# Routed expert rows: slots found by one-hot matmuls, rows gathered tile by tile, results added in DRAM

## The edit

Positions become slot tables without any scatter. Per chunk of ten (node tile, choice) pairs VectorE builds one-hot factors of the position within a slot tile and of the slot tile's number, times four f16 values (node tile, node row + 1, two parts of the weight); TensorE sums their products into a table, from which each slot's node, destination and weight are read. The normalized rows are stored once, in node order, to `x3rows`; the nodes themselves are stored to `ysum`. In the expert loop GpSimd gathers each tile's rows from `x3rows` by an indirect DMA, and adds each tile's weighted results into `ysum` by an indirect DMA that accumulates, one waiting for the one before. `xe` and `ys` have two buffers. At the end one DMA copies `ysum` to the output in DRAM.

```diff
     table = nc.dram_tensor("h_table", (T * P, D), F32).ap()
 
-    slots = nc.dram_tensor("slot_rows", (W * P, D + 1), F32).ap()
-
-    yrows = nc.dram_tensor("expert_rows", (TOPK * T * P + TOPK * P, D), F32).ap()
+    x3rows = nc.dram_tensor("x3_rows", (T * P, D), F32).ap()
+
+    ysum = nc.dram_tensor("y_sum", (T * P + P, D), F32).ap()
...
+        take_i = sb("take_i", [P, 2], I32)
+        dest_i = sb("dest_i", [P, 2], I32)
...
-        xe = late(D + 1)
+        xe = [late(D) for _ in range(2)]
...
-        ys = late(D)
+        ys = [late(D) for _ in range(2)]
...
+        RUN = CHUNK * TOPK
+        hot_r = [spare(RUN * P // 2).bitcast(F16).rearrange("p (n r) -> p n r", n=RUN) for _ in range(2)]
+        hot_w = [spare(RUN * W // 2).bitcast(F16).rearrange("p (n w) -> p n w", n=RUN) for _ in range(2)]
+        marks = [spare(RUN * PARTS_S * W // 2).bitcast(F16).rearrange("p (n q w) -> p n q w", n=RUN, q=PARTS_S) for _ in range(2)]
...
-            sp.wait_ge(consts, 1)
-            sp.dma_start(slots.rearrange("(w p) d -> p w d", p=P),
-                         blank.unsqueeze(1).to_broadcast([P, W, D + 1])).then_inc(slots_zeroed, 16)
...
-            def load_rows(w):
-                sp.dma_start(xe, slots[bass.ts(w, P), :]).then_inc(xe_in, 16)
+            for c in range(NC):
+                rows = slice(c * CHUNK * P, (c + 1) * CHUNK * P)
+                tiles = slice(c * CHUNK, (c + 1) * CHUNK)
+                sp.wait_ge(var_ready, NC + 4 + 2 * c)
+                sp.dma_start(ysum[rows, :].rearrange("(t p) d -> p t d", p=P), xn[:, tiles, :]).then_inc(base_stored, 16)
+                sp.wait_ge(x3_ready, c + 1)
+                sp.dma_start(x3rows[rows, :].rearrange("(t p) d -> p t d", p=P), routed[:, tiles, :]).then_inc(rows_stored, 16)
+            sp.dma_start(ysum[T * P:T * P + P, :], xn[:, 0, :]).then_inc(base_stored, 16)
...
+            with sp.Fori(0, W - 1) as w:
                 load_bias(w + 1)
...
             sp.wait_ge(y_stored, 16 * W)
...
+            sp.dma_start(out.rearrange("n d -> (n d)").rearrange("(a b) -> a b", a=P),
+                         ysum[0:N, :].rearrange("n d -> (n d)").rearrange("(a b) -> a b", a=P)).then_inc(out_stored, 16)
+            sp.wait_ge(out_stored, 16)
...
-            pool.wait_ge(x3_ready, NC)
-            pool.wait_ge(pos_ready, 1)
-            pool.wait_ge(slots_zeroed, 16)
-            for t in range(T):
-                n = P if t < T - 1 else LAST
-                for j in range(TOPK):
-                    g.indirect_dma_start(slots, bass.IndirectOffsetOnAxis(ap=pos_i[0:n, j, t:t + 1].bitcast(U32), axis=0),
-                                         routed[0:n, t, :], None).then_inc(rows_routed, 16)
-
-            with pool.Fori(0, W) as w:
+            pool.wait_ge(slots_known, 1)
+            pool.wait_ge(rows_stored, 16 * NC)
+            pool.wait_ge(base_stored, 16 * (NC + 1))
+
+            def take_rows(w, a):
+                held(pool, passed, slot_index, w + 1)
+                if not isinstance(w, int) or w > 1:
+                    held(pool, passed, xe_transposed, w - 1)
+                g.indirect_dma_start(xe[a], None, x3rows,
+                                     bass.IndirectOffsetOnAxis(ap=take_i[:, a:a + 1].bitcast(U32), axis=0)).then_inc(xe_in[a], 16)
+
+            def add_rows(w, a):
                 held(pool, passed, y_ready, w + (AHEAD + 1))
-                g.indirect_dma_start(yrows, bass.IndirectOffsetOnAxis(ap=dest_i[:, 0:1].bitcast(U32), axis=0), ys, None).then_inc(y_stored, 16)
+                if not isinstance(w, int) or w:
+                    held(pool, passed, y_stored, 16 * w)
+                g.indirect_dma_start(ysum, bass.IndirectOffsetOnAxis(ap=dest_i[:, a:a + 1].bitcast(U32), axis=0), ys[a], None,
+                                     compute_op=ALU.add).then_inc(y_stored, 16)
+
+            for w in range(AHEAD + 2):
+                take_rows(w, w % 2)
+            add_rows(0, 0)
+            with pool.Fori(0, W // 2 - 2) as i:
+                for b in range(2):
+                    take_rows(2 * i + (4 + b), b)
+                    add_rows(2 * i + (1 + b), 1 - b)
+            for w in range(W - 3, W):
+                add_rows(w, w % 2)
 
...
-            def transpose_rows(w):
-                held(pe, passed, xe_in, 16 * w + 16)
+            def transpose_rows(turn, a):
+
+                held(pe, passed, xe_in[a], 16 * turn + 16)
                 for k in range(K):
-                    ins = t_.transpose(bank[6][:, k * P:(k + 1) * P], xe[:, k * P:(k + 1) * P], ident[:, :])
+                    ins = t_.transpose(bank[6][:, k * P:(k + 1) * P], xe[a][:, k * P:(k + 1) * P], ident[:, :])
                 ins.then_inc(xe_transposed, 1)
+
+            for c in range(NC):
+                pe.wait_ge(marks_made, c + 1)
+                for n in range(c * RUN, (c + 1) * RUN):
+                    ins = mm(bank[5][:, 0:PARTS_S * W], hot_r[c % 2][:, n - c * RUN, :], marks[c % 2][:, n - c * RUN, :, :].rearrange("p q w -> p (q w)"),
+                             start=(n == 0), stop=(n == TJ - 1))
+                ins.then_inc(marks_used, 1)
...
+            for c in range(NC):
+                a = slice(c * RUN, (c + 1) * RUN)
+                if c > 1:
+                    dve.wait_ge(marks_used, c - 1)
+                step(v.tensor_tensor(hot_w[c % 2], win_f[:, a].unsqueeze(2).to_broadcast([P, RUN, W]),
+                                     iota_h[:, 0:W].unsqueeze(1).to_broadcast([P, RUN, W]), ALU.is_equal))
+                v.tensor_tensor(hot_r[c % 2], rem_f[:, a].unsqueeze(2).to_broadcast([P, RUN, P]),
+                                iota_h[:, :].unsqueeze(1).to_broadcast([P, RUN, P]), ALU.is_equal)
+                v.tensor_tensor(marks[c % 2], hot_w[c % 2].unsqueeze(2).to_broadcast([P, RUN, PARTS_S, W]),
+                                vals[:, a, :].unsqueeze(3).to_broadcast([P, RUN, PARTS_S, W]), ALU.mult).then_inc(marks_made, 1)
+            dve.wait_ge(marks_used, NC)
+            found = bank[5][:, 0:PARTS_S * W].rearrange("p (q w) -> p q w", q=PARTS_S)
...
+            v.memset(slot_tok[:, W:W + 2], 0)
+            v.tensor_scalar(slot_tok[:, 0:W], tok_f, -1.0, 0.0, ALU.add, ALU.max).then_inc(slots_known, 1)
...
+            def next_rows(w, a):
+
+                v.tensor_copy(take_i[:, a:a + 1], slot_tok[:, bass.ds(w, 1)]).then_inc(slot_index, 1)
+
+            next_rows(0, 0)
+            next_rows(1, 1)
...
-                v.tensor_copy(code_i, xe[:, D:D + 1]).then_inc(code_read, 1)
-                held(dve, passed, code_read, w + 1)
+                next_rows(w + 2, a)
+                held(dve, passed, slot_index, w + 3)
                 for q in range(K):
-                    v.tensor_scalar(xeT_f[:, q * P:(q + 1) * P], bank[6][:, q * P:(q + 1) * P], gcol[:, q:q + 1],
-                                    gcol[:, K + q:K + q + 1], ALU.mult, ALU.add)
...
-                if not isinstance(w, int) or w:
-                    held(dve, passed, y_stored, 16 * w)
-                v.tensor_copy(dest_i[:, :], dest_all[:, bass.ds(w, 1)])
-                v.scalar_tensor_tensor(ys, bank[4 + a][:, 0:D], 1.0 / UP, b2t[:, w % 2, :], ALU.mult, ALU.add).then_inc(y_ready, 1)
+                if not isinstance(w, int) or w > 1:
+                    held(dve, passed, y_stored, 16 * (w - 1))
+                v.tensor_copy(dest_i[:, a:a + 1], slot_dest[:, bass.ds(w, 1)])
+                step(v.scalar_tensor_tensor(ys[a], bank[4 + a][:, 0:D], 1.0 / UP, b2t[:, w % 2, :], ALU.mult, ALU.add))
+                v.tensor_scalar(ys[a], ys[a], slot_w[:, bass.ds(w, 1)], None, ALU.mult).then_inc(y_ready, 1)
 
...
-            for c in range(NC):
-                dve.wait_ge(picked[c], 16 if c < NC - 1 else 32)
-                for t in range(c * CHUNK, (c + 1) * CHUNK):
-                    ins = v.scalar_tensor_tensor(xn[:, t, :], y12[:, t, 0, :], w1c[:, t:t + 1], xn[:, t, :], ALU.mult, ALU.add)
-                step(ins)
-                for t in range(c * CHUNK, (c + 1) * CHUNK):
-                    ins = v.scalar_tensor_tensor(xn[:, t, :], y12[:, t, 1, :], w2c[:, t:t + 1], xn[:, t, :], ALU.mult, ALU.add)
-                ins.then_inc(out_ready, 1)
```

More of the change, by code:

```diff
@@ L162, in gps_layer @@
         zeros = room(512)
-        blank = room(D + 1)
         twice = sb("twice", [HALF, P])
@@ L222, in gps_layer @@
         tl_i = sb("tl_i", [P, E], I32)
-        pos_i = sb("pos_i", [P, TOPK, T], I32)
         tile_f = sb("tile_f", [P, W])
         tile_e = sb("tile_e", [P, W], I32)
+        slot_w = sb("slot_w", [P, W])
+        slot_tok = sb("slot_tok", [P, W + 2], I32)
+        slot_dest = sb("slot_dest", [P, W], I32)
+        take_i = sb("take_i", [P, 2], I32)
+        dest_i = sb("dest_i", [P, 2], I32)
         acc_flat = acc[:, :, :].rearrange("p t d -> p (t d)")
@@ L243, in gps_layer, with spare @@
         bcol = late(KH)
-        ys = late(D)
+        ys = [late(D) for _ in range(2)]
         gcol = late(2 * K)
```

(126 more changed lines are left out.)

## The computation

```python
xn = _layernorm(x)
x = x + gcn(xn, edges) + mix(xn)                        # 3125 x 256
xt = _layernorm(x)
probs = softmax(xt @ Wr + br)                           # 8 experts
top_p, top_idx = top_k(probs, 2)
weights = top_p / top_p.sum(-1)
xe = layernorm(xt)[None] * ln_g[:, None] + ln_b[:, None]
h = gelu(einsum('end,edh->enh', xe, W1) + b1, exact)    # hidden 1024
y = einsum('enh,ehd->end', h, W2) + b2
out = x + (weights[:, :, None] * take_along_axis(y_tok, top_idx)).sum(1)
```

## Where the time went without the edit

| what | value |
|---|---|
| time, median of 3 executions (lowest, highest) | 1342.35 us (1336.78, 1343.05) |
| span of the profiled execution | 1343.0 us |
| TensorE busy | 935.4 us (70%) |
| VectorE busy | 706.0 us (53%) |
| ScalarE busy | 404.5 us (30%) |
| GpSimd busy | 561.3 us (42%) |
| 416 indirect gathers of the graph stage, GpSimd (L500) | 418.6 us, 1006 ns each |
| 50 row scatters, GpSimd (L536) | 86.5 us, 1730 ns each |
| 56 result scatters, GpSimd (L541) | 54.3 us, 970 ns each |
| VectorE is_equal, 128x512 f32 (L1196) | 685 ns each |

### One profiled run, no edit

The page is one execution under the profiler, slowest core; times in us unless marked ns, Lnnn a source line. Parts: engine busy times, 40 slices in busy tenths (PEclk is TensorE's granted clock), DMA queues, the critical chain, the costliest instruction groups (busy, mean ns, idle before and its releaser), DMA issues.

```text
span 1343.0 us, 29634 instructions
## 1 busy us (share of the span) xinstructions
PE 935.4 (70%) x7661; PEld 758.7 (56%) x7662; DVE 706.0 (53%) x1950; ACT 404.5 (30%) x1010; POOL 561.3 (42%) x533
## 2 busy tenths in 40 slices
PE   0798367676676988999853910008989999899970
PEld 0587245555455877777742910007777777777760
DVE  5766344333334655455539578205555555555536
ACT  1233321000002222222202638104444444444430
POOL 0000577777777777777740029850111111111110
PEclk9999679888887989889885555559999999999995
DMA  9900533333333333333339000221221212222218
GB/s 223 259 0 0 168 87 102 103 103 103 102 102 105 110 113 106 113 117 113 112 93 377 32 8 31 82 74 49 59 55 51 59 59 59 53 53 59 59 44 286
DMA packets 91507, 130.28 MB, mean 97 GB/s; under 512 B 25341, under 2 KB 69131, under 8 KB 91483
## 3 DMA queue, kind: packets, MB, share of 16 engines
q0 software_dynamic: 25440, 68.33, 16.8%
q1 hardware_dynamic: 65436, 61.20, 16.2%
q10 hardware_dynamic: 606, 0.45, 0.2%
HBM read 102.32 MB, written 27.61 MB: 97 GB/s over the span
## 4 chain that ended last, share of the span: by engine, by line
PE 39%; POOL 28%; issue 15%; DVE 7%; DMA 6%; ACT 1%; SPq 1%; DVEq 0%; POOLq 0%; ACTq 0%
POOL wall L500 22%; PE bank L973 14%; PE bank L986 11%; POOL slot_rows L536 6%; DMA wall<-h_table,idx_s 3%; PE bank L779 2%; PE bank L786 2%; PE bank L853 2%; PE bank L960 2%; PE bank L948 2%; PE bank L766 1%; DMA wall<-expert_rows 1%; PE bank L949 1%; PE bank L940 1%; SPq L392 1%
## 5 line engine op out<-in xcount | busy, mean ns | idle before, releaser
L500 POOL DMA_INDIRECT wall<-h_table,idx_s x416 | 418.6, 1006 | 250.4 <-DMA h_table<-acc 123.9
L973 PE MATMUL bank<-acc,wall 128*128 128x128 f16 x2688 | 340.6, 222 | 0.5 <-issue 0.4
L986 PE MATMUL bank<-wall,acc 128*128 x1344 | 326.7, 279 | 2.6 <-DVE acc L1500 2.0
L853 PE MATMUL bank<-wall 128*128 (+1 forms) x832 | 246.1, 461 | 98.3 <-POOLq L504 83.1
L853 PEld LDWEIGHTS bank<-wall 128*128 128x128 f32 x832 | 191.7, 237 | 147.9 <-issue 104.1
L973 PEld LDWEIGHTS bank<-acc,wall 128*128 x2688 | 223.2, 98 | 51.6 <-issue 1.7
L541 POOL DMA_INDIRECT expert_rows<-acc,dest_i x56 | 54.3, 970 | 356.2 <-DVE acc L1508 325.6
L719 ACT ACTIVATE acc<-bank,acc 128x128 f32<-128x128 f32 x448 | 121.7, 384 | 187.7 <-PE bank L973 187.3
L536 POOL DMA_INDIRECT slot_rows<-acc,pos_i x50 | 86.5, 1730 | 119.8 <-DVE tile_e L1465 104.8
L986 PEld LDWEIGHTS bank<-wall,acc 128*128 128x128 f16 x1344 | 130.9, 98 | 6.0 <-issue 3.1
L960 PE MATMUL bank<-ident,acc 128*128 128x128 f32 x112 | 23.4, 292 | 147.8 <-DMA acc<-slot_rows 120.8
(11 more groups left out here) (291 smaller groups left out, 1282.0 us busy)
## 6 DMA issues: line engine op xcount, KB each, us to landing
wall<-in_L_ffn_W SPq DMA_DIRECT2D x16, 1024.0 KB, 13.1
slot_rows<-wall SPq DMA_DIRECT2D x1, 7196.0 KB, 39.0
acc<-slot_rows SPq DMA_DIRECT2D x56, 128.5 KB, 2.9
acc<-in_L_ffn_b SPq DMA_DIRECT2D x56, 128.0 KB, 3.4
wall<-h_table,idx_s POOLq DMA_INDIRECT x416
wall<-expert_rows SPq DMA_DIRECT2D x4, 1280.0 KB, 10.8
h_table<-acc SPq DMA_DIRECT2D x5, 640.0 KB, 6.0
xtile<-in_x SPq DMA_DIRECT2D x24, 128.0 KB
```

What stands on the lines that cost most here:

```text
L500: g.indirect_dma_start(ring[:, slot * GT + j, :], None, table, bass.IndirectOffsetOnAxis(ap=idx_s[:, slot, j:j + 1].bitcast(U32), axis=0)) ...
L853: ins = mm(bank[0][:, 0:D], hot[h][:, j, :], ring[:, g % SLOTS * GT + (h * half + j), :], start=(h == 0 and j == 0), stop=(h == 1 and j == ...
L973: ins = mm(bank[2 * a + m // 4][:, m % 4 * P:(m % 4 + 1) * P], pairs[:, e, c:c + P, wh], xeT[a][xh][:, k * P:(k + 1) * P], start=(n == 1), ...
L986: ins = mm(bank[4 + a][:, 0:D], h_pair[a][xh][:, m * P:(m + 1) * P], pairs[:, e, c:c + D, wh], start=(n == 1), stop=(n == KH * len(PARTS)))
```

## Expected

It took GpSimd's 50 row scatters to bound the stretch before the expert loop, then TensorE the loop, about 7 us a step. Sum: 1342 - 24 - 12 + 385 + 78 = 1769; predicted 1770 us, 1670 to 1890 in 8 of 10 cases.

## Timing with the edit

New time over old: 1.2922, so slower.

| | before | after |
|---|---|---|
| time, median (lowest, highest) | 1342.03 us (1336.78, 1343.05), 4 runs | 1733.99 us (1732.6, 1736.85), 4 runs |
| span of the profiled execution | 1343.0 us | 1732.2 us |
| first transposes of the expert loop | 904.5 us | 874.7 us |
| from the first to the last transposes | 379.1 us | 818.3 us |
| from the last transposes to the end | 59.4 us | 39.2 us |

The change makes the kernel slower: ratio 1.2922, 95% interval 1.2891 to 1.2953. The three lower rows split the difference of the two spans without a remainder: 29.8 us earlier at the start of the loop, 439.2 us longer in it, 20.2 us shorter at the end; 439.2 - 29.8 - 20.2 = 389.2 us.

What follows compares the result with a forecast made beforehand.

Steps and rivals of the forecast that it cites:

- The main cause: Expert loop, GpSimd: the gather of tile w + 4 queues behind the add of tile w, costing 385 us over 52 steps.
- The size of the wait: Expert loop: TensorE waits 7.4 us a step for gathered rows; tiles 4 to 55 pay it, 385 us.
- the way to the end of the scatter's issue: Expert loop: from the last matmul's end to the end of the result scatter's issue in the kernel before, 2.8 us.
- the weight multiply: Expert loop: the new multiplication of a tile's results by their weights adds 0.5 us a step.
- the gather's issue: Expert loop, GpSimd: issuing the row gather, waits included, takes 1.3 us a step (1.0 alone in the graph stage).
- its landing: Expert loop: the gathered rows take 2.8 us a step to land.
- The addition for the clock and the shared queue: Expert loop: 1.5 us a step for add transfers ahead of the gather's and for TensorE's lowered clock, 78 us.
- The gain in front: Before the expert loop: without the row scatters, VectorE's one-hot work and weight split end near 880 us, 24 us gained.
- The gain at the end: Tail: reading back (last load 15.65 us) and weighting go, a copy within DRAM and chained adds come; about 12 us gained.
- The other side: Expert loop: gathers slip under a running step, only gains remain, about 1306 us; faster by over 0.5% given 0.05.

## Review

### Why the prediction was right

- **The main cause was named and is shown.** The prediction said that the gather of tile w + 4 stands behind the add of tile w on GpSimd, that the add waits for the last matmul of step w + 2, and that step w + 3 starts with the transposes of tile w + 4, so that TensorE always runs out of work before the gather is even issued. The kernel took 1733.99 us against 1342.03 before; TensorE waited 393.5 us for gathered rows, in 52 steps. With the gathers put one tile further ahead in GpSimd's order, and nothing else altered, it took 1313.72 us, and that wait was 31.6 us. The gathers and the accumulating adds as such cost the loop 16 us (395.1 us long against 379.1 before); the order cost it 423 (818.3 against 395.1), clock included. The change was slower by its order alone: in the right order it is faster than the kernel before (ratio 0.9762).
- **Why a wait in front of one DMA holds the next.** The Trainium skill, "DMA: Bandwidth & Descriptors", in the section on the anatomy of one DMA, says that DMA engines do not wait on semaphores; the issuing engine does, before it dispatches. The trace fits: in all 52 steps the gather's issue starts 0.30 to 0.31 us after the end of the add's. Before the change SyncE loaded the rows, and the waits of the result scatters stood on another queue.
- **The size of the wait.** Forecast 7.4 us a step from four terms: the way to the end of the scatter's issue 2.8 us, the weight multiply 0.5, the gather's issue 1.3, its landing 2.8; 385 us over 52 steps. With filler matmuls that kept the clock at 0.99, the loop stayed 373 us longer than before, 7.2 us a step. That the sum came so near is in part luck. In one step of the trace after (1251.9 to 1259.4 us), 4.3 us passed from the last matmul's end to the end of the add's issue, where 3.3 were forecast: the add's issue took 1.59 us where the plain scatter's had taken 0.97, and GpSimd and VectorE took 0.4 us more around it. From there to the transposes it was 3.2 us, where 4.1 were forecast: the landing of 2.8 us runs from the start of the gather's issue, so that the forecast counted the 1.0 us of that issue twice. The two errors cancelled. With a plain scatter in place of the add the kernel took 1696.8 us, 37 us less, so the add's dearer issue is a small part of the loss.
- **The addition for the clock and the shared queue.** Forecast 1.5 us a step, 78 us, partly for transfers of the add ahead of the gather's. It was the clock: after each wait of 7.5 us a step began at a granted 0.50 (1.2 GHz) and ended at 1.00 (2.4 GHz), and filler matmuls in the wait took 66 us out of the loop. The add's transfers cost nothing that shows: the gather landed in 2.8 us (median), with the add as with a plain scatter in its place, and as in the chain of the graph stage. The Trainium skill, "TensorE: Matmul & The Clock Gate", section on how the clock oscillates in real kernels, describes a loop that waits for a DMA in each tile and so starts each one at the low clock; the trace agrees, with 0.72 on the mean where the loop had 1.00 before.
- **The gain in front.** Forecast 24 us, measured 29.8: the one-hot work, from the last cast of the tile numbers to the start of the weight split, took 30 us, as forecast (31), but the routing also ended some 3 us earlier in the profiled execution. (The start of the loop varies by 2 to 3 us between the profiles: 877.6 us with the gathers put ahead, 874.7 here.) That the scatters alone had held the loop back was right: TensorE now starts as the split ends.
- **The gain at the end.** Forecast 12 us, measured 20.2. The forecast priced only the last load of the reading back (15.65 us) and not the copy within DRAM. After the last add the copy's 3,125 KB landed in 12.0 us, where the reading back, weighting and storing before took 34 us after the last scatter (1309.1 to 1343.0); the chained adds cost about 1 us of that gain.
- **The other side.** The forecast for a gather that slips under the running step was 1306 us; with the gathers put ahead it was 1313.72 us, beside 1345.63 for the kernel before. In those profiles the gains in front and at the end were 46 us and not 36, and 16 us of idle time stayed in the loop, 0.3 us a step.
- **The sum.** The wait (385 us forecast, 373 measured), the clock (78, 66), the gain in front (24, 29.8) and at the end (12, 20.2) were each put 6 to 12 us to the slow side, 38 us together; the forecast of 1769 us lay 35 above the measured 1733.99.

### What to carry to other kernels

On a queue that runs in order, write down for each instruction what it waits for, and ask whether something behind it is needed sooner: a prefetch placed behind a store of the same loop inherits the store's wait. More buffers alone would not change that order (argued; no run had more than two). Two were enough here once the gather was moved ahead by one tile, but for 0.3 us a step. When a loop gains a wait, add to its length what TensorE's clock loses after it; here 7.2 us of wait cost another 1.3 us in each step.

### What was not expected of the hardware

An accumulating indirect DMA of 128 rows to DRAM kept GpSimd 1.59 us and landed in 3.8 us (median), where the plain one took 0.99 and 2.7 us.

GpSimd's indirect DMAs were slow while VectorE split the weights. In the kernel before, seven scatters in that stretch took 6.1 to 6.4 us each, where the median of the 50 was 0.97; in the kernel after, the first gather, issued there, took 6.13 us and the median one 0.99. Every second one there was quick, and VectorE's timeline shows when (start us, us, instruction):

```profile
795.74 6.35 POOL L536 DMA_INDIRECT slot_rows<-acc,pos_i  x1 [104.85 <-DVE tile_e L1465]
800.65 1.32 DVE L1221 COPY wall<-x2s 128x2048 f16 x1 [0.23 <-DVE wall L1218]
802.40 0.98 POOL L536 DMA_INDIRECT slot_rows<-acc,pos_i  x1 [0.31 <-issue]
803.26 2.54 DVE L1218 SCALAR_TENSOR_TENSOR wall<-wall,x2T 128x2048 f16 x1 [1.28 <-ACT x2T L627]
```

VectorE works in bursts of three instructions, two SCALAR_TENSOR_TENSOR and a COPY. All eight slow DMAs began in a burst and ended 0.1 us after it (802.09 against 801.97 here); the quick ones began in VectorE's pauses of 1.2 to 1.3 us between bursts, and behind the last burst. Which instruction of the burst holds GpSimd, and why, no run here tells. The Trainium skill, "GPSIMD Engine Reference", section on key points, says that GpSimd shares its SBUF interfaces with VectorE and contends with some of its instructions; the rows fit that, and do not show it.

Matmuls whose results nobody uses paid for themselves: 28 in each wait made the slow kernel 62 us faster; the same matmuls of the loop took 223 ns and not 254, at a granted clock of 0.99 and not 0.72.
